# Reordering the seam between the attention part and the expert part of a fused block: tile 0's operands split in the last chunk's step, ranks behind the down product, a ring of 12 tiles, unrolled loops

### What is the reference?

```python
mod = (_silu(c) @ wmod).reshape(16, 6, 1, -1)
sa, ca, ga, sb, cb, gb = (mod[:, i] for i in range(6))
ga = (2 * (ga >= 0) - 1) * jnp.maximum(jnp.abs(ga), 0.25)   # gb likewise
h = _layernorm(x) * (1 + ca) + sa
x = x + ga * attn(h)        # k, v, r products of shifted rows; wkv scan; (sigmoid(r) * wkv) @ Wo.T
h = _layernorm(x) * (1 + cb) + sb
x = x + gb * ffn(h)

def ffn(x):
    logits = x @ gate_w.T
    weights, selected = phi_routing(logits)     # top 2 of 8, weights from masked softmaxes
    for e in range(8):
        h = silu(x @ w1[e].T) * (x @ w3[e].T)
        out = out + wte[:, e:e + 1] * (h @ w2[e].T)
```

### What was edited?

The split of tile 0 (its weights and rows, high and low) moves from behind the last chunk's step into it, on ScalarE and VectorE; there VectorE's `place` and `weigh` go behind the attention's last elementwise product. The routing of the chunk before the last one is cut: eight of 13 stages ahead of `norm2`, the others in tile 0's step. On TensorE the ranks of that chunk move from step 0 to step 1, and those of the last chunk from ahead of the down product of step 2 to behind it. In VectorE's tile step the second piece of `last_chunk` stands ahead of `low_weights`, and the last `weigh` moves up by one piece. The ring has 12 tiles instead of 8, GpSimd sends no result before the last scatter of rows, and one of its waits moves behind the first scatter of the next round. The loops over tiles on all engines are written out. An excerpt of the diff:

```diff
-RING = 8
+RING = 12
-HEAD = RING
-FLAT_TO = 2 * RING
+GATES2_AT = SURE_CHUNKS * TILES
-FLAT_FROM = COVERED[0] // RING * RING + (RING if COVERED[0] % RING else 0)
-FETCH_AFTER = {30: (0,), 31: (1,), 32: (2,), 33: (3,)}
+FETCH_AFTER = {n: c for c, n in enumerate(range(COVERED[0] + RING - 1, NT - 1))}
...
-            for j in range(RING):
+            for j in range(SURE):
...
-            for j in range(HEAD, SURE):
-                refill(j)
...
-            for j in range(SURE, FLAT_TO):
-                refill(j)
-                if j >= FLAT_TO - GATE_PARTS:
-                    load_gates2(j - (FLAT_TO - GATE_PARTS))
-            with sp.Fori(FLAT_TO // RING, FLAT_FROM // RING, 1) as i:
-                for b in range(RING):
-                    sp.wait_ge(S(f"y_landed{b}"), i * (16 * HALVES))
-                    load_tile(i * RING + b, b)
+            for j in range(SURE, RING):
+                load_tile(j, j)
...
-            for j in range(FLAT_FROM, NT):
+            for j in range(RING, NT):
                 refill(j)
+                if GATES2_AT <= j < GATES2_AT + GATE_PARTS:
+                    load_gates2(j - GATES2_AT)
                 if j == COVERED[0] + RING - 1:
                     landed(COVERED[0])
-                for c in FETCH_AFTER.get(j, ()):
-                    fetch(c)
+                if j in FETCH_AFTER:
+                    fetch(FETCH_AFTER[j])
...
-            SENDS = {(ROUNDS - 2, TILES - 1): 0, (ROUNDS - 1, TILES): 1, (ROUNDS - 1, TILES + 2): 2}
...
-                    if (r, t) in SENDS:
-                        send(SENDS[r, t], SENDS[r, t] % RING)
-                if r < SINGLE:
-                    pool.wait_ge(S("rows_landed"), PAIR_DMAS * (q + 1))
-                    address(q + 2)
-
-            for j in range(len(SENDS), HEAD):
-                send(j, j % RING)
-            with pool.Fori(HEAD // RING, NT // RING, 1) as i:
-                for b in range(RING):
-                    send(i * RING + b, b)
-            for j in range(NT // RING * RING, NT):
+                    if t == w.start and r == SINGLE:
+                        pool.wait_ge(S("rows_landed"), PAIR_DMAS * SINGLE)
+                        address(SINGLE + 1)
+                if r < SINGLE - 1:
+                    pool.wait_ge(S("rows_landed"), PAIR_DMAS * (r + 1))
+                    address(r + 2)
+
+            for j in range(NT):
                 send(j, j % RING)
...
+            def tile_step(s):
+
+                b = s % RING
+                if s < NT:
+                    gate_up(s, b, 0, first=s < 1)
+                    offs[s] = expert_of(pe, s)
+                if s == 1:
                     pe.wait_ge(S("rows_ready"), NCH - 1)
                     ranks(ROUNDS - 2)
-                if flat and s == 1:
+                if s < NT - 1:
+                    turn_x(s + 1, (s + 1) % RING, loads(s + 1))
+                if s == 1:
                     logits_last()
-                if flat and s == (PLAN_AT + 5) // 2:
+                if s == (PLAN_AT + 5) // 2:
                     plan_out(pBack, plan2, REST, "plan2_ready", "plan2_out")
-                if not flat or s < NT:
-                    gate_up(s, b, 1, first=flat and s < 1)
-                if flat and s == 0:
+                if s < NT:
+                    gate_up(s, b, 1, first=s < 1)
+                if s == 0:
                     turn_last()
-                if flat and s == RANK_AT // 2:
+                if s >= 1:
+                    down(s - 1, (s - 1) % RING, offs.pop(s - 1), first=s == 1)
+                if s == RANK_AT // 2:
                     ranks(ROUNDS - 1)
-                if not flat or s >= 1:
-                    down(s - 1, (b - 1) % RING, offs[b - 1], first=flat and s == 1)
...
             offs = {}
-            for s in range(HEAD):
-                tile_step(s, s, offs)
-            ring_end(offs)
-            pe.wait_ge(S("table2_ready"), 1)
-            with pe.Fori(0, (FLAT_FROM - HEAD) // RING, 1) as i:
-                offs = ring_start()
-                for b in range(RING):
-                    tile_step(i * RING + (HEAD + b), b, offs, i)
-                ring_end(offs)
-            offs = ring_start()
-            for s in range(FLAT_FROM, NT + 1):
-                if s % RING == 0 and s > FLAT_FROM:
-                    offs = {-1: offs[RING - 1]}
-                tile_step(s, s % RING, offs)
+            for s in range(NT + 1):
+                if s == SURE:
+                    pe.wait_ge(S("table2_ready"), 1)
+                tile_step(s)
...
                     act.activation(rexp[:], rtop[:], ACT.Exp, scale=-1.0, bias=rfloor[:, 0:1]).then_inc(S("rexp_ready"), 1)
+                if isinstance(c, int) and c == NCH - 1:
+                    act.wait_ge(S("table1_ready"), 1)
+                    act.wait_ge(S("w13_loaded"), 32)
+                    high_weights(0, 0, first=True)
...
             front(step)
-            act.wait_ge(S("table1_ready"), 1)
-            act.wait_ge(S("w13_loaded"), 32)
-            high_weights(0, 0, first=True)
             high_x(0, 0, first=True)
-            likely(ROUNDS - 2)
             high_weights(1, 1, first=True)
             inv_std(NCH + 3, None, NCH - 1)
             take_x1(NCH - 1)
+            likely(ROUNDS - 2)
             act.preload_act_table(ACT.Silu)
...
-                    tile_step(i * RING + (HEAD + b), b)
-            for s in range(FLAT_FROM, NT + 1):
-                tile_step(s, s % RING)
+                if s + 2 < NT:
+                    high_weights(s + 2, s)
+                if s >= 1:
+                    weigh(s - 1, (s - 1) % RING)
+
+            for s in range(NT + 1):
+                tile_step(s)
...
                 go(STAGES)
                 if isinstance(c, int) and c == NCH - 2:
                     plan_sure(12)
-                if r is not None:
+                last = isinstance(c, int) and c == NCH - 1
+                if last:
+                    dve.wait_ge(S("table1_ready"), 1)
+                    dve.wait_ge(S("w13_loaded"), 32)
+                    low_weights(0, 0)
+                elif r is not None:
                     place(r)
                 if has1:
                     decay_args(c + 1)
-                if r is not None:
+                if r is not None and not last:
                     weigh(r)
                 dve.wait_ge(S("num_ready"), c + 1)
                 if is0:
                     gate_wo(2)
                 dve.wait_ge(S("gfac_ready"), c + 1)
                 dve.tensor_tensor(yT[:], mean[:, 1, :], gfac[:], ALU.mult).then_inc(S("yT_ready"), 1)
+                if last:
+                    place(r)
+                    low_x(0, 0)
+                    weigh(r)
...
+                last_chunk(2 * s)
...
+                if s < NT:
+                    hidden(s, s, 1, first=s < 2)
+                last_chunk(2 * s + 1)
+                if s + 2 == SURE:
                     dve.wait_ge(S("table2_ready"), 1)
-                if not flat or s + 2 < NT:
-                    low_weights(s + 2, b)
-                if flat and s < HEAD:
-                    last_chunk(2 * s + 1)
+                if s + 2 < NT:
+                    low_weights(s + 2, s)
...
-            go_last = router(ROUNDS - 1)
+            go_next, go_last = router(ROUNDS - 2), router(ROUNDS - 1)
 
             def last_chunk(s):
 
                 if s == 0:
+                    go_next(STAGES)
+                elif s == 1:
                     place(ROUNDS - 2)
-                elif s == 1:
                     weigh(ROUNDS - 2)
                     count_rows(cnts[:, 2, :], ROUNDS - 1)
...
                 elif s == RANK_AT:
                     place(ROUNDS - 1)
+                    weigh(ROUNDS - 1)
                 elif s == RANK_AT + 1:
-                    weigh(ROUNDS - 1)
                     dve.wait_ge(S("ranks_read"), ROUNDS)
...
-            dve.wait_ge(S("table1_ready"), 1)
-            dve.wait_ge(S("w13_loaded"), 32)
-            low_weights(0, 0)
-            low_x(0, 0)
             count_rows(cnts[:, 1, :], ROUNDS - 2)
             dve.wait_ge(S("logits_read"), NCH - 1)
-            go = router(ROUNDS - 2)
-            go(10)
+            go_next(2)
             dve.wait_ge(S("attn_ready"), NCH)
             settle(dve)
-            stats2(NCH - 1, lambda: go(2))
-            go(STAGES)
+            stats2(NCH - 1, lambda: go_next(2))
+            go_next(4)
+            norm2(NCH - 1, lambda: None)
             low_weights(1, 1)
-            norm2(NCH - 1, lambda: None)
-            for s in range(HEAD):
-                tile_step(s, s % RING)
-            with dve.Fori(0, (FLAT_FROM - HEAD) // RING, 1) as i:
-                for b in range(RING):
-                    tile_step(i * RING + (HEAD + b), b)
-            dve.wait_ge(S("gates2_loaded"), 16 * GATE_PARTS)
-            for s in range(FLAT_FROM, NT + 1):
-                tile_step(s, s % RING)
+            for s in range(NT + 1):
```

(106 more changed lines are left out.)

### What did one profiled run look like?

One profiled execution on the slowest core, in us unless ns is written; L12 is line 12 of the kernel. 1 busy time (PEld: TensorE's weight loads), 2 busy tenths in 40 slices (PEclk: granted clock), 3 DMA queues, 4 the chain that ended last, 5 costly groups with the idle time before them and its releaser, 6 DMA issues.

```text
span 344.3 us, 7407 instructions
## 1 busy us (share of the span) xinstructions
PE 295.7 (86%) x2076; PEld 249.3 (72%) x2077; DVE 248.1 (72%) x651; ACT 227.6 (66%) x421; POOL 163.4 (47%) x179
## 2 busy tenths in 40 slices
PE   8897896887768476979999999999999999999930
PEld 4333533445334266979999999999999999999930
DVE  5599988989999968677765566555655587778631
ACT  4679789697874855776666666666676666666410
POOL 3000000077647767777776455445544554455440
PEclk9988989989998856999999999999999999999995
DMA  7799200001101143112434322122113451180431
GB/s 237 213 316 432 106 0 1 0 31 46 46 27 39 54 117 94 55 50 92 150 95 155 123 60 58 41 61 61 54 55 108 124 176 49 40 253 10 125 107 46
DMA packets 23519, 33.63 MB, mean 98 GB/s; under 512 B 4348, under 2 KB 17315, under 8 KB 23104
## 3 DMA queue, kind: packets, MB, share of 16 engines
q1 hardware_dynamic: 18240, 24.19, 23.0%
q0 software_dynamic: 4544, 8.47, 7.5%
q10 hardware_dynamic: 704, 0.60, 0.5%
HBM read 20.54 MB, written 13.62 MB: 99 GB/s over the span
## 4 chain that ended last, share of the span: by engine, by line
PE 56%; DVE 20%; issue 8%; ACT 8%; DMA 5%; DVEq 1%; POOL 1%; ACTq 1%; SPq 0%; POOLq 0%
PE bank L717 19%; PE bank L704 10%; PE bank L705 10%; PE bank L706 10%; DVE pmax L1091 2%; PE bank L652 2%; DVE arena L1108 1%; DVE xn L1046 1%; DVE bn L1018 1%; DMA wproj<-in_wproj 1%; ACT hT L837 1%; ACT xs L799 1%; DMA hrow<-gate_scratch 1%; DVE arena L1127 1%; PE bank L598 1%
## 5 line engine op out<-in xcount | busy, mean ns | idle before, releaser
L474 POOL DMA_INDIRECT choice_rows<-arena,X x78 | 90.5, 1160 | 79.3 <-ACT arena L953 65.2
L704 PE MATMUL bank<-xTh,wh 128*128 128x256 f32 x312 | 95.2, 305 | 2.6 <-DVE xTl L1360 2.5
L1354 DVE TENSOR_TENSOR wl<-w,wh 128x1024 fp32r<-128x1024 f32 x39 | 47.8, 1226 | 60.7 <-ACT wh L911 50.7
L705 PE MATMUL bank<-xTl,wh 128*128 128x256 f32 x312 | 89.0, 285 | 0.0
L706 PE MATMUL bank<-xTh,wl 128*128 128x256 f32 x312 | 89.0, 285 | 0.0
L717 PE MATMUL bank<-w,arena 128*128 x624 | 76.0, 275 | 0.9 <-ACT arena L953 0.9
L717 PEld LDWEIGHTS bank<-w,arena 128*128 128x128 f32 x624 | 72.9, 192 | 1.1 <-issue 1.1
L704 PEld LDWEIGHTS bank<-xTh,wh 128*128 128x128 f32 x312 | 59.8, 192 | 3.2 <-issue 2.8
L488 POOL DMA_INDIRECT expert_rows<-hrow,slot x32 | 35.1, 1098 | 55.5 <-issue 55.5
L705 PEld LDWEIGHTS bank<-xTl,wh 128*128 128x128 f32 x312 | 60.1, 193 | 0.0
L911 ACT ACTIVATE wh<-w 128x1024 fp32r x39 | 41.2, 1057 | 28.6 <-PE bank L706 25.5
(11 more groups left out here) (182 smaller groups left out, 404.9 us busy)
## 6 DMA issues: line engine op xcount, KB each, us to landing
w<-in_w SPq DMA_DIRECT2D x3, 2048.0 KB, 14.3
X<-expert_rows SPq DMA_DIRECT2D x39, 130.0 KB, 2.1
hrow<-choice_rows SPq DMA_DIRECT2D x7, 512.0 KB, 4.5
expert_rows<-padrow SPq DMA_DIRECT2D x16, 130.0 KB, 3.5
out<-xs SPq DMA_DIRECT2D x7, 256.0 KB, 4.7
choice_rows<-arena,X POOLq DMA_INDIRECT x78, 2.7
arena<-gate_scratch SPq DMA_DIRECT2D x4, 256.0 KB, 3.7
hrow<-gate_scratch SPq DMA_DIRECT2D x2, 384.0 KB, 4.6
```

Source lines behind the costliest of these rows:

```text
L474: pool.indirect_dma_start(y_d, bass.IndirectOffsetOnAxis(ap=X[b][:, k, C:C + 1].bitcast(U32), axis=0), yy[b][:, k, :], None, bounds_check= ...
L704: pe.matmul(to, high, xh, start=True, stop=False)
L705: pe.matmul(to, high, xl, start=False, stop=False)
L1354: dve.tensor_tensor(wl[b % 2][:].bitcast(F32R), w13_of[:, :, bass.ds(off, F)], wh[b % 2][:], ALU.subtract)\
```

### How fast was the old version?

| | us |
|---|---|
| median of 3 runs | 347.22 (346.61 to 348.94) |
| profiled execution | 346.13, its span 344.3 |
| PE busy | 295.7 (86% of the span) |
| DVE busy | 248.1 (72%) |
| ACT busy | 227.6 (66%) |
| POOL busy | 163.4 (47%) |
| mean granted clock of PE | 0.939 |

### Did it help?

New time over old: 0.9891, so faster.

The changed kernel took 344.38 us (median of 4 runs, 343.32 to 344.59); the kernel before, in runs on the same chip, 348.08 (346.61 to 349.02). The ratio is 0.9891 (95% interval 0.9844 to 0.9938): 1.1% faster, or 3.7 us.

What follows compares the result with a forecast made beforehand. TensorE was taken to bound the kernel from about 153 us, so what counts is how much sooner its dense stretch begins. The terms -2.1 - 2.0 + 1.4 = -2.7 gave 344.5 us, range 342.3 to 347.3.

Steps and rivals of the forecast that it cites:

- Nothing to gain inside the dense stretch: From about 153 us TensorE is busy 151.26 of 151.30 us; ring, later results and unrolled loops find no idle time.
- they keep tile 9 in time: GpSimd's last scatter of rows comes sooner without three results in between, keeping tile 9 in time; no size given.
- The ranks behind the down product, -2.0: Before the dense stretch: the down product fills TensorE's 2.03 us wait for the last choices, -2.0 us.
- Tile 0 made early, -2.1: Halves made in the last chunk's step start tile 0 when the attention product ends; about 0.4 of 2.53 us wait stays.
- Something comes back, +1.4: At tile 1, TensorE waits longer and half the tile runs at half clock: 12 instructions take as long again, +1.4 us.
- slower case: Half clock through tiles 1 and 2, +4.2 for +1.4; waits of some 0.5 us for tiles 4 to 6, +1.5: 348.8 us.

### Why was the prediction right?

The kernel became faster because TensorE's dense stretch of expert tiles begins about 3 us sooner (tile 3 at 149.45 us instead of 152.39), and because tile 9's rows are there in time for it. Most of the gain comes from two parts together: with the ring of 12, GpSimd's later results, the unrolled loops and the ranks behind the down product, but without tile 0's early halves (its split in the last chunk's step), the kernel took 344.76 us, a ratio of 0.9937 to the kernel before, where the whole change has 0.9891.

The prediction was 344.5 us and the measurement 344.38. That they lie so close is in part luck. The forecast gain of 2.7 us was counted from 347.22; beside the changed kernel the kernel before took 348.08, so the measured gain is 3.7 us (2.2 to 5.4 by the interval), while the two profiled executions differ by 2.1. A gain of over 1% had been given the smaller chance, 0.38, against 0.52 for within 1%. And the terms of the sum were off in both directions.

- *Nothing to gain inside the dense stretch.* Right. It was said that the ring of 12, the later results and the unrolled loops find no idle time to remove. Alone they gave a ratio of 1.0009 (0.9985 to 1.0034), and a tile takes 4.87 us in both kernels.
- *But they keep tile 9 in time.* Right, and worth far more than the words suggested: it stood in the sum at nothing. With the ring of 8 and the early results put back into the changed kernel it took 350.53 us, 6.2 more, and was slower than the kernel before: TensorE reached tile 9 ahead of its rows, stood 4.6 us, and ran on at a granted clock of 0.78. The ranks' new place tells the same: put alone into the kernel before it cost 0.9% (351.12 us, a wait of 5.3 us for tile 9); in the kernel with the new ring, the later results and the unrolled loops the same edit brought 0.7% (344.76 us). In the kernel before, rows asked for at 175.22 landed some 2.1 us later, and TensorE turned them at 178.62: 1.3 us of slack, less than the gain at the seam. In the two slower kernels the rows were also asked for later, at 178.28 and 179.12, which makes up most of their waits.
- *The ranks behind the down product, -2.0.* Right in what it does, and too small. The wait of 2.03 us for VectorE's last choices is gone; in the changed kernel the choices end at 149.13, while the down product is still at work (147.41 to 149.19). From the kernel with the ring, the later results and the unrolled loops alone to the one with this edit on top the median fell from 347.88 to 344.76, 3.1 us. That is more than the wait, and rows show what else can hang on it: behind a wait of 1.80 us, with the ring alone, the next 16 instructions took 3.46 us instead of 1.95, as the granted clock fell, and behind one of 1.62, in the changed kernel with the ranks ahead of the down product again, 3.38. The trace of the kernel before shows no such fall behind its 2.03, so this is not in every execution, and the prediction, which had only that trace, did not count it.
- *Tile 0 made early, -2.1.* Too large. Tile 0 began 1.7 us sooner (129.10 for 130.82), as the attention product that it waits for ended 0.9 later (129.19 for 128.30): `place` now stands behind the last elementwise product, and TensorE, which needs the ranks' bank for the turn of the chunk's rows, waits 1.68 us for it. The prediction had not seen that wait. One trace each is a rough measure here: in the four traces without the early halves tile 0 began between 129.70 and 131.62, in the four with them between 129.10 and 129.22.
- *Something comes back, +1.4.* Nearly right in size, 1.30 us, and wrong in what it is made of. Half of tile 1 at the lower clock had been counted as an addition. It did run so: its first 12 instructions took 2.73 us at a granted clock of 0.50; with the clock kept by added products they took 1.52, so 1.2 us. But the kernel before had paid for the lower clock in tile 0, with 17 of 24 instructions, and the changed kernel runs tile 0 at the full clock. From tile 0's first product to the first down product TensorE's busy time fell by 0.68 us (11.06 to 10.38) and its idle time rose by 1.98 (1.08 to 3.06), in waits of 1.60 for the last chunk's norm, which was 0.48 before, and of 1.34 for tile 1's low half. The Trainium skill, "TensorE: Matmul & The Clock Gate", section "HAM oscillation — how this bites in real kernels", says that after a long wait for data the next burst of products starts at the lower clock; this trace agrees at tile 1, with 0.23 us for each of the 12 instructions at 0.50 and 0.13 at 1.00, while behind the wait of 2.03 us in the kernel before the clock did not fall.
- *What the early halves are worth.* At the first down product nothing is left of tile 0's lead: without the early halves, and with the other two parts, tile 0 began at 130.37, yet the first down product started at the same time (142.47 against 142.54). In all four traces with the early halves it started between 142.38 and 142.54, in the four without between 141.82 and 143.75. In the time they do count where TensorE waits for the choices: with the ranks ahead of the down product and the new ring they gave 0.9931 (0.9905 to 0.9956), where that ring alone has 1.0009. How, the traces do not show: the last choices end at 149.01 to 149.13 with the early halves, and without them at 148.70, 149.25, 150.27 and 150.53. With the ranks behind the down product, the intervals of with and without (0.9844 to 0.9938, 0.991 to 0.9963) overlap. So whether the early halves bring anything beside the ranks stays open.

Small amounts were given back later: tiles 6 and 35 came some 0.4 us late each, which brings the lead of 2.9 us at tile 3 down to 2.2 at the end. At the first, VectorE makes both pieces of the plan ahead of the low weights, which the prediction had named, in its slower case, for tiles 4 to 6; it happened once. At the second, ScalarE and VectorE each needed about 1.03 us to load the expert's number into a register, where the median is 0.3.

### What carries over to other kernels?

When a change makes the busiest engine arrive sooner, look for the next thing that it will be handed, and how much slack that has in the trace: here tile 9's rows had 1.3 us of slack, and on the old ring, where they also came 3 to 4 us later than in the trace of before, a change that gained 2 us and more at the seam became a loss of 2 to 3. A lower clock at one place is only a cost of the change if the kernel before did not have it at another. What two changes at one seam bring together is measured by a table of with and without; here each alone brought 0.7% on the new ring and both 1.1%, with intervals too wide to say that they add up. Work that waits for another engine's choice goes behind the work that waits for nothing.

### What did the runs show of the hardware?

GpSimd's scatters took about 0.96 us, and some 1.2 to 2.04. In all eight traces, 57 of the 59 long ones between 125 and 186 us began while VectorE was at a `low_weights` subtraction (two inputs from SBUF, 1.23 us), 0.06 to 0.83 us behind its start, and ended 0.8 to 0.9 us behind its end. The other two, of 1.43 us, stand ahead of the first such subtraction, at 125.23 and 126.51 in the two kernels with the new ring and no early halves. Scatters that began ahead of a subtraction, or over 0.85 us behind its start, took at most 1.18; a single one, 0.03 us behind a start, was not long either. The timelines of the changed kernel with the ring of 8, first VectorE's subtractions, then GpSimd's scatters:

```profile
152.15 1.22 DVE L1323 TENSOR_TENSOR wl<-w,wh 128x1024 fp32r<-128x1024 f32 x1 [0.67 <-issue]
...
156.69 1.23 DVE L1323 TENSOR_TENSOR wl<-w,wh 128x1024 fp32r<-128x1024 f32 x1 [0.56 <-issue]
...
165.31 1.22 DVE L1323 TENSOR_TENSOR wl<-w,wh 128x1024 fp32r<-128x1024 f32 x1 [0.82 <-issue]
```

```profile
151.06 0.96 POOL L480 DMA_INDIRECT expert_rows<-hrow,slot_last  x1 [0.31 <-issue]
152.33 1.89 POOL L480 DMA_INDIRECT expert_rows<-hrow,slot_last  x1 [0.30 <-issue]
...
157.08 1.70 POOL L466 DMA_INDIRECT choice_rows<-arena,X  x1 [0.30 <-issue]
...
165.52 1.84 POOL L480 DMA_INDIRECT expert_rows<-hrow,slot_last  x1 [0.30 <-issue]
...
174.72 0.96 POOL L480 DMA_INDIRECT expert_rows<-hrow,slot_last  x1 [0.30 <-issue]
```

The scatter of 152.33 begins 0.18 us into a subtraction that ends at 153.37, and lasts to 154.22: the rest of the subtraction and some 0.85 more, as if it started anew. Up to the last scatter six long ones cost 4.3 us here, and three cost 1.65 in the kernel before; the difference is about the 2.67 us by which that scatter comes later. In the kernel before with only the ranks moved, six cost 3.6 us up to its last scatter at 174.44. By this reading the time of tile 9's rows hung on how two engines' rhythms fell, which the expectations had not reckoned with. No run moved the subtraction by itself, so the cause is read from the alignment and not tested. The Trainium skill, "SBUF — State Buffer", section "Who interferes with whom", says that a VectorE instruction with two SBUF inputs contends with a GpSimd instruction that reads SBUF; the rows of these scatters, which read their row numbers from SBUF, agree.
